# Attention and feed-forward block on eight cores: the second norm's apply on VectorE, later chunk steps, and a preload for the last tile

## What was changed

ScalarE no longer normalizes the chunks of tiles 0 to 2; VectorE does. Chunk `c` begins at step 24 + 12c of a tile instead of 24 + 10c. Chunks 12 and 13 (the first two of the last tile) are loaded during the last unit but for the last head's 128 columns, which VectorE copies from `xs`; their statistics are moved accordingly. Chunk loads are issued one at a time, one a unit, and the adapter matrices a unit earlier. Feed-forward matmuls that begin a group in the same bank as the one before start at a step's boundary. In the last tile the banks alternate, the transposes stand at matmuls 9, 15, 21 and 27 of a group, and each adapter product after matmul 5 of the next group.

```diff
 def ln2_base(c):
-    return 24 + 10 * c
+    return 24 + 12 * c
...
 def bank(f):
         g = f % NFG
-        return 0 if g in (31, 1) else g % 2
+        return 0 if f < 3 * NFG - 1 and g in (31, 1) else g % 2
...
+    def ffn_begun(sg):
+
+        i = ffn_upto(sg)
+        f, m = divmod(i, FMM)
+        if f >= 1 and ffn_upto(sg - 1) < FMM * f and bank(f) == bank(f - 1):
+            return FMM * f
+        return i
...
-                    for i in range(ffn_upto(sg - 1), ffn_upto(sg)):
+                    for i in range(ffn_begun(sg - 1), ffn_begun(sg)):
                         pe_f(t, i)
...
-        for i in range(ffn_upto(1535), (3 * NFG - 1) * FMM):
+        for i in range(ffn_begun(1535), (3 * NFG - 1) * FMM):
             pe_f(t, i)
-        for c in range(4):
+        for c in range(5):
             for m in range(FMM):
                 pe_f(t, (3 * NFG - 1 + c) * FMM + m)
-                if m in (14, 19, 24, 29):
-                    pe_ln2_transposes(t, 12 + c, (m - 14) // 5)
-            pe_ax(t, 12 + c)
-        for i in range((3 * NFG + 3) * FMM, 4 * NFG * FMM):
+                if c >= 1 and m == 5:
+                    pe_ax(t, 11 + c)
+                if c < 4 and m in (9, 15, 21, 27):
+                    pe_ln2_transposes(t, 12 + c, (m - 9) // 6)
+        for i in range((3 * NFG + 4) * FMM, 4 * NFG * FMM):
             pe_f(t, i)
...
     def act_apply2(s, cc, q):
         if q == 0:
             s.wait_ge(s_n2, cc + 1)
-        if cc >= 13:
-            s.wait_ge(s_t2, 4 * cc - 3 + q)
-        elif cc >= 1:
-            s.wait_ge(s_t2, 4 * cc)
+        if q == 3 and cc in (12, 13):
+            s.wait_ge(s_lh, cc - 11)
+        s.wait_ge(s_t2, 4 * cc if cc == 12 else 4 * cc - 3 + q)
...
                         if step == b + 5:
                             act_rsqrt2(s, cc)
-                        if b + 7 <= step < b + 11:
-                            act_apply2(s, cc, step - b - 7)
...
+    def dve_last_head(v, cc):
+        if cc == 12:
+            v.wait_ge(s_x1, NU)
+        buf, landed, count = x1_at(cc)
+        v.wait_ge(landed, count)
+        v.tensor_copy(buf[:, 3968:4096], xs[1][:, cc - 12, :]).then_inc(s_lh, 1)
+
+    def dve_stats2_last(v, cc):
+        v.wait_ge(s_lh, cc - 11)
+        v.bn_stats(stat[cc % 2][:, 42:48], x1_at(cc)[0][:, 3584:4096]).then_inc(s_b2, 1)
...
+    def dve_apply2(v, cc, q):
+        if q == 0:
+            v.wait_ge(s_n2, cc + 1)
+            if cc >= 1:
+                v.wait_ge(s_t2, 4 * cc)
+        v.tensor_scalar(xn2[:, q * 1024:(q + 1) * 1024], x1_at(cc)[0][:, q * 1024:(q + 1) * 1024],
+                        rr[cc % 2][:, 0:1], nm[cc % 2][:, 0:1], OP.mult, OP.add).then_inc(s_p2, 1)
...
                             dve_nm2(v, cc)
+                        if b + 7 <= step < b + 11:
+                            dve_apply2(v, cc, step - b - 7)
...
+                if u == NU - 1 and p >= 12:
+                    dve_stats2(v, 12, p - 12)
         dve_x1(v, NU - 1)
-        dve_f(v, 3 * NFG - 3)
-        for q in range(4):
-            dve_stats2(v, 12, q)
+        dve_last_head(v, 12)
+        dve_last_head(v, 13)
+        dve_stats2_last(v, 12)
         dve_aggr2(v, 12)
         dve_nm2(v, 12)
+        for q in range(4):
+            dve_stats2(v, 13, q)
+        dve_stats2_last(v, 13)
+        dve_aggr2(v, 13)
+        dve_f(v, 3 * NFG - 3)
         dve_f(v, 3 * NFG - 2)
         for c in range(4):
             for b in range(4):
                 dve_t2evict(v, 12 + c, b)
-                if c < 3:
-                    dve_stats2(v, 13 + c, b)
-            if c < 3:
-                dve_aggr2(v, 13 + c)
-            dve_f(v, 3 * NFG - 1 + c)
             if c < 3:
                 dve_nm2(v, 13 + c)
+            if c < 2:
+                for q in range(4):
+                    dve_stats2(v, 14 + c, q)
+                dve_aggr2(v, 14 + c)
+            dve_f(v, 3 * NFG - 1 + c)
             dve_ax(v, 12 + c)
...
     def sp_x1load(y, cc):
         if c == 0:
             y.wait_ge(s_q, 4 * H)
             y.wait_ge(s_xo[0], 16 * 16 * (tt + 1))
-            y.wait_ge(s_xo[1], 16 * 16 * (tt + 1))
+            y.wait_ge(s_xo[1], 16 * 16 * (tt + 1) - (16 if tt == 3 else 0))
...
-        y.dma_start(buf[:], out[row:row + 128, :]).then_inc(landed, 16)
+        cols = 3968 if cc in (12, 13) else 4096
+        y.dma_start(buf[:, 0:cols], out[row:row + 128, 0:cols]).then_inc(landed, 16)
...
-            if u == H:
+            if u == H - 1:
+                y.wait_ge(s_q, 4 * H)
                 y.wait_ge(s_ls, 16 * 42)
                 y.dma_start(AcT[:].rearrange("p c r -> p (c r)"), acT_d[:, :]).then_inc(s_ab, 16)
                 y.dma_start(BcT[:], bcT_d[:, :]).then_inc(s_ab, 16)
             if tt >= 1 and h == 0:
                 sp_x1load(y, cc)
-                sp_x1load(y, cc + 1)
-            if tt >= 1 and h == 3:
-                sp_x1load(y, cc + 3)
+            if u == NU - 1:
+                sp_x1load(y, 12)
+                sp_x1load(y, 13)
...
-            if tt >= 1 and h == 2:
-                sp_x1load(y, cc + 2)
+            if tt >= 1 and h <= 2:
+                sp_x1load(y, cc + 1 + h)
...
         sp_x1store(y, NU - 1)
-        sp_x1load(y, 12)
-        sp_x1load(y, 13)
         for k in range(2, 8):
             sp_wf(y, 24, k)
         sp_x1load(y, 14)
```

More of the change, by code:

```diff
@@ L292, in build_program @@
     s_b2, s_a2, s_l2, s_r2, s_n2, s_p2 = (sem(n) for n in ("b2", "a2", "l2", "r2", "n2", "p2"))
+    s_lh = sem("lh")
     s_t2, s_e2 = sem("t2p"), sem("t2e")
@@ L668, in act_rsqrt2 @@
         s.wait_ge(s_l2, cc + 1)
+        if cc >= 2:
+            s.wait_ge(s_p2, 4 * (cc - 1))
         s.activation(rr[cc % 2][:], lnv[cc % 2][:], AF.Exp, scale=-0.5).then_inc(s_r2, 1)
@@ L901, in dve_stats2 @@
         for c in (2 * q, 2 * q + 1):
-            bs = v.bn_stats(stat[cc % 2][:, c * 6:(c + 1) * 6], buf[:, c * 512:(c + 1) * 512])
-        if q == 3:
+            if c < 7 or cc not in (12, 13):
+                bs = v.bn_stats(stat[cc % 2][:, c * 6:(c + 1) * 6], buf[:, c * 512:(c + 1) * 512])
+        if q == 3 and cc not in (12, 13):
             bs.then_inc(s_b2, 1)
+    def dve_last_head(v, cc):
[7 more added lines that the diff above has]
+        v.bn_stats(stat[cc % 2][:, 42:48], x1_at(cc)[0][:, 3584:4096]).then_inc(s_b2, 1)
     def dve_aggr2(v, cc):
@@ L1161, in sp_x1load @@
             y.wait_ge(s_xo[0], 16 * 16 * (tt + 1))
-            y.wait_ge(s_xo[1], 16 * 16 * (tt + 1))
+            y.wait_ge(s_xo[1], 16 * 16 * (tt + 1) - (16 if tt == 3 else 0))
         if cc == 14:
+            y.wait_ge(s_xo[1], 16 * 64)
             y.wait_ge(s_qk, 16 * NU)
@@ L1307, in pool_out @@
         g.wait_ge(s_fe, f + 1)
+        if f == 3 * NFG:
+            g.wait_ge(s_xo[0], 16 * 64)
+            g.wait_ge(s_xo[1], 16 * 64)
         g.dma_start(out[row:row + 128, fb * 512:(fb + 1) * 512], fo[f % 2][:],
```

## What the kernel has to compute

```python
x = x + attention(layernorm(x), wq, bq, wk, bk, wv, bv)    # x: (4, 4096, 4096) f32
x = x + ffn(layernorm(x), gate, kernel, bias, lora_A, lora_B, lora_A_shared, lora_B_shared)

def attention(x, ...):      # 32 heads of 128, 8 key/value heads, rotary embedding
    q = rope(x @ wq + bq); k = rope(x @ wk + bk); v = x @ wv + bv
    probs = softmax(einsum('bqhd,bkhd->bhqk', q, repeat(k)) / sqrt(128))
    return einsum('bhqk,bkhd->bqhd', probs, repeat(v))

def ffn(x, ...):            # adapters blended by gate, rank 32, and a shared one
    return (x @ kernel + bias
            + (x @ A_eff.T) @ B_eff.T
            + (x @ lora_A_shared.T) @ lora_B_shared.T)
```

## Baseline

| | |
|---|---|
| time before, median of 3 runs | 4779.65 us |
| profiled execution | 4776.07 us |
| span of its slowest core (core 6) | 4774.5 us |
| spans of all cores | 4753.4 to 4774.5 us |
| TensorE busy | 4653.3 us (97%) |
| ScalarE busy | 2673.7 us (56%) |
| VectorE busy | 1198.1 us (25%) |
| exponentials (L662) | 2048 of 1112 ns |
| feed-forward bank copies (L895) | 128 of 690 ns |
| loads of chunks (`x1c<-out`) | 16 of 2048 KB |

### Its profile

How to read it: one execution, slowest core, us unless ns; L and a number is a source line. 1 busy time by engine, 2 the same in 40 slices (tenths; PEclk the granted TensorE clock), 3 DMA queues, 4 the chain that set the end, 5 groups by cost and what they waited for, 6 DMA issues and landing times.

```text
span 4774.5 us, 91769 instructions; the slowest of 8 cores (4753.4 to 4774.5 us)
## 1 busy us (share of the span) xinstructions
PE 4653.3 (97%) x35392; PEld 2671.5 (56%) x35392; DVE 1198.1 (25%) x2311; ACT 2673.7 (56%) x2545; POOL 184.6 (4%) x272
## 2 busy tenths in 40 slices
PE   6999999999999999999989999999999999999898
PEld 5444544445555555555556666666666666666543
DVE  4524542123333333333230101131010120101210
ACT  4313330014444444444688888888888888888500
POOL 0000000000000000000000000000000000000011
PEclk8999999999999999999999999999999999999999
DMA  8645643355555555554577889844444644544665
GB/s 229 174 99 147 183 129 64 73 123 131 128 121 131 120 133 124 130 128 118 139 183 148 182 156 172 199 143 105 126 112 112 160 132 116 122 115 107 187 155 125
DMA packets 470576, 654.12 MB, mean 137 GB/s; under 512 B 167499, under 2 KB 357963, under 8 KB 446155
## 3 DMA queue, kind: packets, MB, share of 16 engines
q1 hardware_dynamic: 415581, 449.96, 32.3%
q0 software_dynamic: 38592, 146.82, 20.8%
q10 hardware_dynamic: 15984, 51.47, 3.3%
HBM read 596.74 MB, written 131.09 MB: 152 GB/s over the span
## 4 chain that ended last, share of the span: by engine, by line
PE 91%; DMA 3%; ACT 2%; issue 2%; DVE 1%; SPq 0%; ACTq 0%; DVEq 0%; POOL 0%; POOLq 0%
PE pO L453 19%; PE pF L413 19%; PE st L436 18%; PE pF L522 17%; PE st L398 17%; ACT PT L662 1%; DMA x1c<-out 1%; ACT xn L678 1%; DMA k_d<-ost 1%; DMA qb<-q_d 1%; DVE stat L902 1%; PE pF L529 1%; DMA xh<-x_full 1%; PE pF L347 1%; PE pO L347 0%
## 5 line engine op out<-in xcount | busy, mean ns | idle before, releaser
L662 ACT ACTIVATE PT<-st,shift_b 128x1024 bf16<-128x1024 f32 x2048 | 2260.9, 1112 | 881.8 <-PE st L436 880.8
L453 PEld LDWEIGHTS pO<-vb,PT 128*128 128x128 bf16 x16384 | 1092.2, 98 | 514.0 <-issue 54.9
L453 PE MATMUL pO<-vb,PT 128*128 128x129 bf16 x16384 | 1264.1, 220 | 9.3 <-DVE xs L886 1.8
L436 PE MATMUL st<-qb,kb 128*128 128x512 bf16 x4096 | 1219.9, 379 | 22.4 <-ACT PT L662 16.9
L413 PE MATMUL pF<-XT,Wq 128*128 128x512 bf16 x4096 | 1035.8, 379 | 0.0
L522 PE MATMUL pF<-Wf,xn2T 128*128 128x512 bf16 x3072 | 909.7, 380 | 10.5 <-DVE fo L895 10.1
L398 PE MATMUL st<-XT,Wq 128*128 128x512 bf16 x3680 | 812.4, 380 | 2.2 <-ACT XT L607 0.8
L398 PEld LDWEIGHTS st<-XT,Wq 128*128 128x128 bf16 x3680 | 356.1, 98 | 415.2 <-issue 5.3
L413 PEld LDWEIGHTS pF<-XT,Wq 128*128 128x128 bf16 x4096 | 380.5, 98 | 366.7
L895 DVE COPY fo<-pF 128x512 f32<-128x512 f32 x128 | 88.3, 690 | 1660.4 <-PE pF L529 1660.3
L522 PEld LDWEIGHTS pF<-Wf,xn2T 128*128 128x128 bf16 x3072 | 292.7, 98 | 331.4 <-issue 17.4
(11 more groups left out here) (80 smaller groups left out, 1574.5 us busy)
## 6 DMA issues: line engine op xcount, KB each, us to landing
Wf<-wfb_d SPq DMA_DIRECT2D x192, 512.0 KB, 5.3
xh<-x_full ACTq DMA_DIRECT2D x41, 1024.0 KB, 7.6
Wq<-wq POOLq DMA_DIRECT2D x32, 1024.0 KB, 9.1
xs<-x_full SPq DMA_DIRECT2D x128, 256.0 KB, 3.8
out<-xs SPq DMA_DIRECT2D x128, 256.0 KB, 3.9
Wf<-wff POOLq DMA_DIRECT2D x64, 512.0 KB, 9.1
x1c<-out SPq DMA_DIRECT2D x16, 2048.0 KB, 11.6
wfb_d<-Wf SPq DMA_DIRECT2D x8, 4096.0 KB, 21.6
```

Of the source, the lines that this page charges most:

```text
L436: mm = t.matmul(st[p % 2][:, c * 512:(c + 1) * 512], keys[:, (2 * p + c) * 128:(2 * p + c + 1) * 128], qb[u % 2][:], start=True, stop=True)
L453: mm = t.matmul(pOt[b][:, 0:129], PT[G % NPT][:, c * 512 + b * 128:c * 512 + b * 128 + 128], vb[kk % 2][:, 2 * p + c, 0:129], start=(p == ...
L662: s.activation(PT[G % NPT][:], st[p % 2][:], AF.Exp, scale=1.0 / math.sqrt(128.0), bias=shift_b[:, 0:1]).then_inc(s_exp, 1)
```

## Forecast, written ahead of the run

The prediction took TensorE, busy 97% of the span, to set the time. Gains of 9 + 3 + 17 = 29 us on 4779.65 us gave a forecast of 4750 us, range 4734 to 4772.

## Measured

The edit saved 0.72% of the run time.

The changed kernel takes 4744.70 us (median), the kernel before 4777.79 us: ratio 0.9928, 95% interval [0.9912, 0.9944]. That is 33 us, 0.7%. The forecast was 4750 us, 4734 to 4772.

What follows compares the result with a forecast made beforehand.

Steps and rivals of the forecast that it cites:

- TensorE bounds the kernel: Whole kernel: TensorE is busy 97% of the span, so only its idle stretches can be won, three of them here.
- The start of the second tile: Before feed-forward begins: taking normalizing off ScalarE (9.9 us before step 48) and landing the first chunk sooner wins 9 us.
- The earlier first chunk: Second tile's start: adapter matrices issued a head earlier and second chunk's load later should land it sooner; no separate size.
- The later tiles and the banks: Later tiles: the same normalizing, and matmuls that reused an undrained bank, win 3 us; the waits leave only a few.
- The last tile: 17 us of at most 23: After attention ends: preloading chunks twelve and thirteen wins 17 us; some wait returns as chunk fourteen's load queues behind weights.
- The floor of about 54 us: Last tile: TensorE's groups, adapter products and transposes need about 54 of 77 us, so at most 23 us can be won.
- The way to slower: Every tile: VectorE, in order, drains feed-forward banks late, some 5 us a tile; with nothing won at the end, 4795 us.
- The sum: 29 us: Whole kernel: 9 us, 3 us and 17 us won, together 29 us or 0.6% of 4779.65 us.

## Afterwards

### Why the prediction was right in sum and wrong in the size of one step

The change made the kernel faster by 33 us, 0.9928 of the time before with the interval [0.9912, 0.9944]; 29 us had been forecast. The main cause is two things of nearly equal size, each shown by a run that took it away.

**VectorE normalizes, ScalarE doesn't: 20 us in units 31 to 127** (a unit is one head of one tile of 512 queries, measured between VectorE's reciprocals, medians over the eight cores of one profiled execution). Those units took 2135.2 us before and 2114.8 us after. With only the normalizing put back on ScalarE they took 2138.4 us, so the whole gain there is gone. The time of the whole kernel gives the move less: 4753.7 to 4755.8 us against 4740.3 to 4746.6, some 13 us, and 17 us are left to the kernel before, which took 4772.6 beside it. So the move is worth 13 to 20 us. The rest of the change in that part (chunks 12 steps apart, other load times, the adapter matrices earlier, groups begun at a step's boundary) wins nothing without it: the starts of the two later tiles took 126.4 us each, where they took 124.6 and 124.8 before. The reason is read from one unit at the start of the last tile. In the kernel before:

```profile
3813.53:3841.81 28.28, 26.45 (x288) 17.81 (x286) 17.23 (x34) 25.48 (x29) 0.85 (x1) 1.00 0.50 146
```

(length, then busy time of PE, PEld, DVE, ACT.) ScalarE is at 25.5 of 28.3 us, and its exponentials stand behind normalizing instructions of 1233 ns. The same unit with the change:

```profile
3802.80:3828.39 25.59, 24.88 (x270) 17.22 (x273) 17.22 (x32) 18.31 (x20) 0.85 (x1) 1.00 0.69 231
```

ScalarE falls to 18.3 us, and the unit lasts 0.7 us longer than TensorE is busy. With the normalizing back on ScalarE the same unit took 28.2 us again. VectorE had the room: over the five units at that tile's start it is busy 54.8 us of 120.0, where it was busy 42.6 of 124.8. It takes 808 ns for what cost ScalarE 1233.

The Trainium skill, "VectorE: DVE Perf Modes", section on the perf-mode tier table, has such an operation on fp32 in SBUF run at twice the base rate, 1227 ns for 2048 elements; an estimate from that and the page's clock of 0.96 GHz is 694 ns for 1024. The trace agrees that it is faster than one element a cycle, which would be 1067 ns by that clock, and differs on the figure: 808 ns measured.

**The last tile: 18.3 us, which takes both the preload and the second bank.** From the last value product to the last matmul it took 285.2 us before and 266.9 after. Before, feed-forward groups 94 to 98 shared one bank, and VectorE copied group 94 out of it only after chunk 12's statistics, which waited for chunk 12's load: TensorE waited 9.66 us there on core 6 (6.1 to 9.7 on the eight cores), the longest wait of this part. With the two chunks loaded after the last head again it took 277.5 us; with the preload kept but groups 94 to 98 in one bank as before, 283.4 us, only 1.8 less than before. The new order of VectorE's list puts the statistics of chunks 14 and 15 in front of the copies of groups 95 and 96, each one group earlier than it was. With alternating banks nobody waits for those copies; with one bank TensorE waited 8.05 and 6.06 us for them. A third part was never taken away: the new places of the transposes and of the adapter products. Before, TensorE waited 5.7 us in all ahead of the four adapter products, for the copies of the transposed blocks, and in no run with the new places does it wait there. That they give some of the 18.3 us is likely, but not shown.

Now the prediction's steps.

- *TensorE bounds the kernel, and only its idle time can be won.* Right: away from the tile starts a unit lasts 21.52 us before and after, and the change moves it by 0.02 us on average.
- *The start of the second tile: 9 us, from ScalarE's 9.9 us of normalizing and an earlier first chunk.* Right in size, 10.5 us, and right in its main reason: with only the normalizing back on ScalarE this stretch took 141.4 us, against 142.4 before and 132.0 with the change. The earlier first chunk gave nothing that can be told from scatter. It came about: the statistics of chunk 0 began 45.8 us after the last projection matmul began before and 42.9 us with the change (medians of eight cores, ranges 42.5 to 48.5 and 38.5 to 46.2). But with the adapter matrices' load back in its old place the stretch took 132.7 us, against 131.6 on the same cores. The early load held the key loads back instead, and unit 31 grew from 16.9 to 19.3 us. The change doesn't spread the chunk loads one a unit either: the first unit of a tile still issues two chunk loads, 0.9 us apart in place of 0.4, and only the third and fourth have a unit each, one unit earlier than before.
- *The later tiles and the banks: 3 us, since the waits leave only a few.* Wrong in size: 10.7 us (4.5 and 4.9 at the two tile starts, 1.3 in the long stretches). The list of TensorE's waits after 2450 us in the kernel before held 6.6 us for ScalarE and 1.6 us for VectorE, which the forecast passed over. The banks had no part in it: with ScalarE normalizing and the new group boundaries kept, the long stretches took 581.7, 581.6 and 580.3 us, exactly as before; that 1.3 us too is the engine move's.
- *The last tile: 17 us of at most 23, with some wait back behind chunk 14's load.* Right in size, 18.3, and right on the wait: 4.5 us on core 0, 1.7 to 5.9 on the eight. Incomplete in its parts. The sum was built on the preload alone, and the preload with the old banks won 1.8 us. The floor of about 54 us, for TensorE's own work from the last head to group 99, was sound: it is now 60 us with the same work in it. That wait isn't won by moving the load: with chunk 14's load ahead of the weights it vanished, TensorE waited 6.5 us for the weights instead, and the stretch took 269.2 us. In the kernel after, from 4493 to 4498 us, the row reads

```profile
4493.00:4498.00 5.00, 4.42 (x22) 2.72 (x24) 1.71 (x3) 0.00 (x0) 0.77 (x1) 0.50 1.03 395
```

  The 16 DMA engines moved 395 GB/s and had no idle time (share 1.03).

  The Trainium skill, "DMA: Bandwidth & Descriptors", section on measured bandwidth, has 425 GB/s for 16 MB from HBM into SBUF with the other core of the pair idle; the row is 7% below it.
- *The way to slower, VectorE in order draining banks late.* It didn't come about. From 2450 us to the last head TensorE waited for VectorE 1.3 us in all on core 0, where it was 2.3 us before (core 6). In the last tile the alternating banks prevent it: the run with the old banks shows just this, twice there, at 14 us on core 0 (16.2 us of waits for the copy instead of 4.5 us for the transposes' copies, and a slower clock behind them).
- *The sum: 29 us.* The three steps add to 39.5 us on the median core, 10 more than forecast, three quarters of it in the later tiles. The whole gained only 33, as the slowest core gained less. Part of that is the stage ahead of unit 31, which the change doesn't touch: core 0, the slowest after, came out of it 8 us later than the median core, and core 6, the slowest before, 5 us later. That the sum came out so near is partly luck.

### What to carry to other kernels

Where the whole is bound by one engine, look at the stretches where a second engine gets extra work, and compare its busy time with the length of one unit there: 25.5 of 28.3 us marked the cost that a 56% average hid. The share need not be that high: with the normalizing back on ScalarE two units took 1.8 to 2.0 us more though ScalarE was busy only 22.1 of 27.3 and 22.8 of 27.5 us; TensorE waited for exponentials seven times there, 2.4 us in all. Add up the small waits of a list before calling them small; they told 8.2 of the 10.7 us won in the later tiles. And when work is moved forward in an engine's list, look at what it comes to stand in front of, since a copy behind it may be what a buffer waits for: the preload and the new order without the second bank gave 1.8 of 18.3 us. A single pair of cores can mislead: where cores of one kernel differ by up to 13 us in a stretch, as at the start of the second tile, compare medians over all of them.

### What the runs showed of the hardware

- Normalizing 128x1024 f32 to bf16 takes VectorE 808 ns and ScalarE 1233 ns. VectorE's copy of 128x1024 bf16 from PSUM takes 691 ns.
- A stall costs more than its length. After the 4.49 us wait in the last tile TensorE's granted clock was 0.50 (1.2 of 2.4 GHz) from 4493 to 4498 us (row above), and six matmuls took

```profile
4494.37 2.76 PE L523 MATMUL pF<-Wf,xn3T 128*128 128x512 bf16 x6
```

  where the same six took 1.46 us ahead of the wait. At 4499.66 the speed was back: six in 1.46 us. Over the 90 us behind the last value product the mean granted clock was 0.905 to 0.943 on the eight cores before, with waits of up to 9.7 us there, and 0.962 to 1.000 after.
